# An attention pipeline of four buffers instead of three, with the transposed row maxima and second scores one step later

**Profiler page.** One profiled execution on the slowest core, in us unless ns is written; L12 is line 12 of the kernel. 1 busy time (PEld: TensorE's weight loads), 2 busy tenths in 40 slices (PEclk: granted clock), 3 DMA queues, 4 the chain that ended last, 5 costly groups with the idle time before them and its releaser, 6 DMA issues. The chain is left out here.

```text
span 5053.7 us, 216326 instructions
## 1 busy us (share of the span) xinstructions
PE 4052.0 (80%) x85076; PEld 2954.2 (58%) x85076; DVE 3037.9 (60%) x10848; ACT 2112.7 (42%) x5737; POOL 2990.8 (59%) x4946
## 2 busy tenths in 40 slices
PE   7989977254899888656999998658879988888888
PEld 6776754132566666423777774335547766667766
DVE  4655558432444688786555654853336668877766
ACT  4554446011344455365555554112225543345532
POOL 5666632276454788687555661048876677776620
PEclk9999988555999988656999996879989999999999
DMA  3000002433100122200000002124340000000000
GB/s 91 5 9 18 18 26 57 76 63 54 35 0 0 21 36 36 33 0 1 1 0 14 19 18 51 43 50 76 71 78 10 0 13 16 16 9 0 0 10 25
DMA packets 380466, 138.96 MB, mean 27 GB/s; under 512 B 216486, under 2 KB 373238, under 8 KB 380054
## 3 DMA queue, kind: packets, MB, share of 16 engines
q1 hardware_dynamic: 345430, 107.60, 9.0%
q0 software_dynamic: 34816, 28.34, 3.9%
HBM read 91.46 MB, written 43.85 MB: 27 GB/s over the span
## 5 line engine op out<-in xcount | busy, mean ns | idle before, releaser
L1041 DVE TENSOR_REDUCE rowmax<-ps 128x16 f32<-128x1024 f32 x512 | 626.8, 1224 | 582.4 <-PE ps L678 582.0
L696 PE MATMUL ps<-prob,kT 32*64 32x256 f32 x9216 | 789.4, 411 | 10.3 <-issue 4.3
L721 PE MATMUL ps<-v,probT 64*64 64x64 f32 x36864 | 764.4, 227 | 4.0 <-ACT probT L891 2.5
L891 ACT ACTIVATE probT<-ps 128x1024 f32<-128x1024 f32 x512 | 522.8, 1021 | 536.3 <-PE ps L708 535.8
L721 PEld LDWEIGHTS ps<-v,probT 64*64 64x64 f32 x36864 | 683.3, 140 | 96.1 <-issue 88.1
L678 PE MATMUL ps<-kblock,qT 32*64 32x256 f32 x8192 | 707.3, 414 | 4.2 <-issue 3.8
L585 POOL TENSOR_TENSOR kblock<-kT,key_scale 128x512 f32<-128x512 f32 x576 | 599.3, 1040 | 26.7 <-ACT kT L869 17.2
L561 POOL TENSOR_TENSOR vareps<-moments,eps 128x1 f32<-128x1 f32 x521 | 99.6, 191 | 869.0 <-DVE negmean L1015 869.0
L587 POOL TENSOR_TENSOR prob<-qT,key_scale 128x512 f32<-128x512 f32 x576 | 601.2, 1044 | 0.0
L784 PE MATMUL ps<-consts,xn 128*128 128x128 f32 x576 | 189.3, 329 | 353.2 <-DVE rowmax L1050 202.5
L708 PEld LDWEIGHTS ps<-mT,pick_bf 32*64 32x64 bf16 x16384 | 331.3, 109 | 184.3 <-issue 33.2
(11 more groups left out here) (380 smaller groups left out, 9639.5 us busy)
## 6 DMA issues: line engine op xcount, KB each, us to landing
ctxT<-in_ctxT SPq DMA_DIRECT2D x256, 64.0 KB, 1.9
held<-in_g_w SPq DMA_DIRECT2D x16, 836.0 KB
ctxT<-in_ctxT SPq DMA_DIRECT2D x256, 32.0 KB, 1.8
table<-prob SPq DMA_DIRECT2D x32, 256.0 KB, 2.3
x_dram<-x_res SPq DMA_DIRECT2D x32, 256.0 KB, 2.4
x_res<-x_dram SPq DMA_DIRECT2D x16, 512.0 KB, 6.9
x_res<-in_x SPq DMA_DIRECT2D x8, 512.0 KB, 7.8
x_res<-in_e_w SPq DMA_DIRECT2D x64, 64.0 KB
```

The costliest lines, as they stand in the source:

```text
L696: mm = nc.tensor.matmul(out.rearrange("p (h s) -> p h s", h=GH), k.kT[rows, buf, S * b:S * b + S], k.qblock[rows, buf, :, S * b:S * b + S] ...
L721: mm = nc.tensor.matmul(k.ps_o[S * b:S * b + S, u, S * hh:S * hh + S], k.probT[rows, buf, at:at + S], k.v9[rows, buf, (HD + 1) * h:(HD + 1 ...
L891: nc.scalar.activation(k.probT[:, b4, :], k.s2.rearrange("p c n -> p (c n)"), ACT.Exp).then_inc(soft.did["guard_done" if soft.name == "L1_ ...
L1041: nc.vector.tensor_reduce(spread, heads, AX.X, ALU.max).then_inc(soft.did["max_raw"], 1)
```

**Timings so far.**

| what | value |
|---|---|
| median of 3 | 5037.16 us (5036.87 to 5046.47) |
| profiled execution, its time | 5055.49 us |
| its span | 5053.7 us |
| TensorE matmul busy | 4052.0 us (80%) |
| VectorE busy | 3037.9 us (60%) |
| GpSimd busy | 2990.8 us (59%) |
| ScalarE busy | 2112.7 us (42%) |
| mean granted TensorE clock | 0.888 |

**Task.**

```python
def _L0_attn_ref(x, Wq, Wk, Wv, Wo, bo, Aq, Bq, Ak, Bk, Av, Bv, Ao, Bo):
    ...
    q = _split_heads(_lora_linear(x, Wq, Aq, Bq), b, n)
    k = _split_heads(_lora_linear(x, Wk, Ak, Bk), b, n)
    v = _split_heads(_lora_linear(x, Wv, Av, Bv), b, n)
    attn = jnp.einsum('bhnd,bhmd->bhnm', q, k) * SCALE
    attn = jax.nn.softmax(attn, axis=-1)
    out = jnp.einsum('bhnm,bhmd->bhnd', attn, v)
    out = out.transpose(0, 2, 1, 3).reshape(b, n, c)
    return _lora_linear(out, Wo, Ao, Bo, bias=bo)
...
x = x + _L0_attn_ref(_layernorm(x, axis=-1), L0_attn_Wq, ...)
x = x + _L0_xattn_ref(_layernorm(x, axis=-1), ctx_1024, ctx_1024, 1, ...)
x = x + _L0_ffn_ref(_layernorm(x, axis=-1), ...)
...
```

**Change tried.** The tiles get four buffers and the loop bodies four steps. The maxima of a tile are transposed, and its second scores, exponential, mix and everything behind them done, one step later (back 5 instead of 4, and so on). On TensorE the transpose of the normalised tile no longer stands behind the long list of waits, but only behind its own. The waits for the scores' PSUM banks (`scores_writable`) stand ahead of the mix in attentions that add mask or bias rows (L0_xattn, L1_attn, L2_attn) and behind it in the other softmax attentions; L3_xattn keeps its waits ahead. The pipeline is one step deeper. To make room in SBUF, some tiles of other phases become views of existing ones.

```diff
@@ -289,7 +289,7 @@
 
 
 
-NB = 3
+NB = 4
 CHAINS = [["L0_attn", "L0_xattn"], ["L1_attn", "L1_xattn"], ["L2_attn", "L2_xattn"], ["L3_attn", "L3_xattn", "L3_ffn"]]
 
 
...
@@ -323,17 +323,17 @@
 
 def depth_of(name):
 
-    return {"L1_xattn": 12, "L3_xattn": 10}.get(name, 8)
+    return {"L1_xattn": 13, "L3_xattn": 11}.get(name, 9)
 
 
 def mix_back(name):
 
-    return 6 if name == "L1_xattn" else 5
+    return 7 if name == "L1_xattn" else 6
 
 
 def post_back(name):
 
-    return {"L1_xattn": 9, "L3_xattn": 7}[name]
+    return {"L1_xattn": 10, "L3_xattn": 8}[name]
 
 
 def upto(it, back, ends, count=TILES):
...
@@ -495,27 +495,27 @@
         def step(it, par, ends):
             par += first
             if active(it, 1, ends):
-                passed(c.yv_psum, first + it - 3)
+                passed(c.yv_psum, first + it - NB)
                 passed(did["ctx_loaded"], 32 * upto(it - 1, 1, ends))
...
@@ -594,7 +594,7 @@
                                     ALU.min).then_inc(guarded.did["v_low_done"], 1)
             after(pool, c, "v_high_done", it, 3)
             after(pool, c, "v_low_done", it, 3)
-            after(pool, c, "o_psum", it, 6)
+            after(pool, c, "o_psum", it, 3 + NB)
             nc.gpsimd.tensor_tensor(values(k, b3), heads_of(k.v_low[:, :]), heads_of(k.v_high[:, :]),
                                     ALU.add).then_inc(guarded.did["v_done"], 1)
         if norm is not None:
...
@@ -724,10 +724,24 @@
                                       start=True, stop=True, tile_position=(S * r, S * b))
         return mm
 
+    def values_mixable(mixes, it, mb):
+        if mixes is not None:
+            after(pe, c, "exp_done", it, mb)
+            after(pe, c, "v_done", it, mb)
+            after(pe, c, "on_done", it, mb + 1)
+
+    def scores_writable(score1, score2, it):
+        if score1 is not None:
+            after(pe, c, "max_done", it, 4)
+            after(pe, c, "kblock_done", it, 3)
+        if score2 is not None:
+            after(pe, c, scores_read(c, it, 6), it, 6)
+            after(pe, c, "qblock_done", it, 5)
+
     def step(it, par):
-        b1, b2, b3, b4, b5, b6, b7 = ((par - back) % NB for back in (1, 2, 3, 4, 5, 6, 7))
-        norm, project, score1, score2 = c.part(it, 1), c.part(it, 2), c.part(it, 3), c.part(it, 4)
-        value, turn, out = score1, c.part(it, 6), c.part(it, 7)
+        b1, b2, b3, b5, b7, b8 = ((par - back) % NB for back in (1, 2, 3, 5, 7, 8))
+        norm, project, score1, score2 = c.part(it, 1), c.part(it, 2), c.part(it, 3), c.part(it, 5)
+        value, turn, out = score1, c.part(it, 7), c.part(it, 8)
         turn = turn if turn is not None and turn.projects else None
         out = out if out is not None and out.projects else None
         mixes, mb = c.mixing(it)
...
@@ -737,10 +751,10 @@
         mm = None
         if value is not None or turn is not None or out is not None:
             after(pe, c, values_read(c, it, 4), it, 4)
-            after(pe, c, "y_read", it, 8)
-            after(pe, c, "oT_done", it, 7)
+            after(pe, c, "y_read", it, 9)
+            after(pe, c, "oT_done", it, 8)
         if out is not None:
-            mm = nc.tensor.matmul(k.ps_y, k.oT[:, b7, :], weights(out, 3), start=True, stop=True)
+            mm = nc.tensor.matmul(k.ps_y, k.oT[:, b8, :], weights(out, 3), start=True, stop=True)
         if value is not None:
             source, wv = k.ctxT[:, b3, :] if value.cross else k.xnT[:, b3, :], weights(value, 2)
             if value.softmax:
...
@@ -749,8 +763,8 @@
             else:
                 mm = nc.tensor.matmul(k.ps_v, source[:, 0:P], wv, start=True, stop=True)
         if turn is not None:
-            after(pe, c, "on_done", it, 6)
-            mm = nc.tensor.transpose(k.ps_oT, k.o[:, b6, :], k.ident)
+            after(pe, c, "on_done", it, 7)
+            mm = nc.tensor.transpose(k.ps_oT, k.o[:, b7, :], k.ident)
         if mm is not None:
             mm.then_inc(c.yv_psum, 1)
 
...
@@ -758,33 +772,26 @@
         after(pe, c, "kT_done", it, 3)
         if c.steady is None:
             after(pe, c, "xT_done", it, 2)
-            after(pe, c, "mT_done", it, 5)
+            after(pe, c, "mT_done", it, 6)
         if project is not None:
             if project.cross:
                 after(pe, c, "ctx_loaded", it, 2, each=32)
             nc.tensor.matmul(k.ps_q, weights(project, 0), k.xnT[:, b2, 0:P], start=True, stop=True)
             mm = nc.tensor.matmul(k.ps_k, weights(project, 1),
                                   k.ctxT[:, b2, 0:P] if project.cross else k.xnT[:, b2, 0:P], start=True, stop=True)
-        if mixes is not None:
-            after(pe, c, "exp_done", it, mb)
-            after(pe, c, "v_done", it, mb)
-            if not mixes.projects or not mixes.softmax:
-                after(pe, c, "on_done", it, mb + 1)
-        if score2 is not None:
-            after(pe, c, scores_read(c, it, 5), it, 5)
-        if score1 is not None:
-            after(pe, c, "max_done", it, 4)
-            after(pe, c, "kblock_done", it, 3)
-        if score2 is not None and (score1 is None or score1.did is not score2.did):
-            after(pe, c, "kblock_done", it, 4)
-        if score2 is not None:
-            after(pe, c, "qblock_done", it, 4)
+        early = less is None or any(part is not None and part.added for part in (score1, score2))
+        if less is None:
+            values_mixable(mixes, it, mb)
+            scores_writable(score1, score2, it)
         if norm is not None:
             after(pe, c, "xn_done", it, 1)
             mm = nc.tensor.transpose(k.ps_xT, k.xn[:, b1, :], k.ident)
         if less is not None:
-            after(pe, c, "max_done", it, 4)
-            mm = nc.tensor.matmul(k.ps_mT, top_halves(k.rowmax[:, b4, :]), k.ident_bf[:, :], start=True, stop=True)
+            values_mixable(mixes, it, mb)
+            if early:
+                scores_writable(score1, score2, it)
+            after(pe, c, "max_done", it, 5)
+            mm = nc.tensor.matmul(k.ps_mT, top_halves(k.rowmax[:, b5, :]), k.ident_bf[:, :], start=True, stop=True)
         if mm is not None:
             mm.then_inc(c.front_psum, 1)
 
...
@@ -792,6 +799,8 @@
             for hh in range(HEADS // 2):
                 mm = mix(mixes, (par - mb) % NB, hh)
             mm.then_inc(mixes.did["o_psum"], 1)
+        if not early:
+            scores_writable(score1, score2, it)
         for bk in range(2):
             if score1 is not None and score1.added:
                 add_rows(score1, k.s1, 0, bk)
...
@@ -801,24 +810,24 @@
         if score1 is not None:
             query_scores(score1, b3, low).then_inc(score1.did["low_rows"], 1)
         if score2 is not None:
-            mm = key_scores(score2, b4, high, first=not score2.added)
+            mm = key_scores(score2, b5, high, first=not score2.added)
             if less is not None:
-                after(pe, c, "mT_done", it, 4)
+                after(pe, c, "mT_done", it, 5)
                 for h in range(GH):
-                    mm = less_max(less, b4, h, high)
+                    mm = less_max(less, b5, h, high)
             mm.then_inc(score2.did["first_rows"], 1)
 
         if score1 is not None:
             after(pe, c, "low_rows", it, 3)
             query_scores(score1, b3, high).then_inc(score1.did["s1_psum"], 1)
         if score2 is not None:
-            after(pe, c, "first_rows", it, 4)
-            mm = key_scores(score2, b4, low, first=False)
+            after(pe, c, "first_rows", it, 5)
+            mm = key_scores(score2, b5, low, first=False)
             if less is not None:
                 for h in range(GH):
-                    mm = less_max(less, b4, h, low)
+                    mm = less_max(less, b5, h, low)
             mm.then_inc(score2.did["s2_psum"], 1)
-    c.run(pe, step, depth=8)
+    c.run(pe, step, depth=9)
 
 
 def attention_act(k, act, c):
...
@@ -826,26 +835,26 @@
     nc = k.nc
 
     def step(it, par):
-        b1, b2, b3, b4, b5, b6 = ((par - back) % NB for back in (1, 2, 3, 4, 5, 6))
-        start, norm, project, value, soft, plain, turn = (c.part(it, back) for back in range(7))
+        b1, b2, b3, b5, b6, b7 = ((par - back) % NB for back in (1, 2, 3, 5, 6, 7))
+        start, norm, project, value, soft, plain, turn = (c.part(it, back) for back in (0, 1, 2, 3, 5, 6, 7))
         turn = turn if turn is not None and turn.projects else None
         soft = soft if soft is not None and soft.softmax else None
         plain = plain if plain is not None and plain.name == "L3_xattn" else None
         if turn is not None:
             act.wait_ge(c.yv_psum, it - 2)
...
@@ -884,11 +893,11 @@
         if post is not None:
             buf = (par - back) % NB
             after(act, c, *moment(post.name, "nmr_done", it, back, 1))
-            nc.scalar.activation(k.post[:, buf, :], k.post[:, buf, :], ACT.Identity, scale=k.rstd[:, buf, 1:2],
```

(97 more changed lines are left out.)

19 lines of the change are left out of this document (10 added, 9 removed).

**Estimate beforehand.** TensorE was taken to set the pace in the attention chains, idling mostly ahead of one transpose. Saving 112 us, less 20 for filling and 20 for added waits, gave 72 us less: 4965 us, range 4915 to 5030.

**After the run.** New time over old: 0.972, so faster.

The changed kernel took 4899.15 us (median of four, 4894.26 to 4902.91) beside 5039.39 us before (median of four runs): ratio 0.972, 95% interval 0.9708 to 0.9733, some 140 us less. The profiled execution spans 4898.2 us; TensorE is busy 4007.7 us (82%), VectorE 3203.4 us (65%), and the mean granted clock is 0.889 (0.888 before).

A forecast was written before the change was run, and what follows sets the result against it.

The forecast's parts named there:

- TensorE's one gap is closed by work that needs no maxima: Ahead of the normalised tile's transpose, 353.2 us idle over 576 tiles: transposes and mostly the mix run while VectorE makes maxima.
- 0.29 us of handling the waits remain in each step: TensorE's list of waits ahead of the transpose: 0.29 us per tile stays, as where nothing is late.
- the excess of 0.36 us: TensorE's wait for the row maxima, 0.65 us against 0.29 us; the excess goes on 312 tiles, 112 us saved.
- Filling and draining costs 15 to 20 us: Four chains get one more step to fill and drain, at most 5 us each, some 15 to 20 us in all.
- Two more waits cost 20 us: One or two more waits per step, partly between mix and scores: 0.04 us a tile, some 20 us.
- In the attentions with added rows the transpose alone covers the excess: There only the 0.33 us transpose gets ahead of the waits, about the size of the 0.36 us excess.
- The slower side: Second gap, exponential's wait and filling outweigh the 112 us: sum +23 us, about 5060 us; chance of slower 0.10.
- A second gap between the product and the scores: Slower case: waits between mix and scores cost 0.29 us on 320 tiles, 93 us in place of 20.
- 22 us for ScalarE's exponential taking over the old wait: Slower case: ScalarE's exponential takes over a fifth of TensorE's old wait for the maxima, 22 us.

**Why the forecast had the side and half the size.**

**The main cause: TensorE's order, not the deeper pipeline.** In each step TensorE had a list of waits ahead of its first transpose. Among them was the wait for VectorE's row maxima, which must be taken before the one bank of the first scores is written again; it mostly ended last, and the rest of the list was worked off behind it. Meanwhile TensorE stood still, though it had work that needs no maxima. The change put the transpose of the normalised tile in front of the list in all eight softmax attentions, and in five attentions it put the 1.16 us product of probabilities and values in front of the wait for the maxima too. In L0_attn the idle time per tile fell from 0.43 to 0.08 us. With the deeper pipeline and four buffers but the old order, the kernel took 5061 us, 1.0035 times the time before. With three buffers and no extra step, but the product of probabilities and values ahead of the maxima in all eight softmax attentions, it took 4856 us, 0.9622 times. With that order and the deeper pipeline it took 4885 us, 0.9674 times. The change itself took 4899 us, 0.972 times. So the order makes the whole gain, and the depth takes back 0.35 to 0.5 per cent of the time.

**"TensorE's one gap is closed by work that needs no maxima": right, but not in L1_xattn.** The waits that ended with the maxima fell from 202.5 us to 17.9 us. With the waits put back ahead of the product, in the deep pipeline, they were 170.6 us again and the kernel took 4987 us. In L1_xattn, however, where 61.7 us of the 202.5 us stood, TensorE idles as before (1.19 and 1.18 us per tile), now mostly for other signals.

**"0.29 us of handling the waits remain in each step": wrong, and this is the step that failed.** The forecast took the 0.29 us per tile that the profile shows where nothing was late, called it a fixed price of the list, and counted only the excess of 0.36 us on 312 tiles, 112 us. But the gap is what is left when the queued matmuls run out before the list is through. With the transpose and the product in front, 0.08, 0.05 and 0.09 us per tile are left in L0_attn, L2_xattn and L3_attn, down from 0.43, 0.49 and 0.48 us; had 0.29 us remained in these three, the idle time would be some 42 us larger. Nor is 0.29 us a fixed size: with the deeper pipeline and the old order, L0_attn has 44 gaps of 0.45 us that end with no late signal. In the three attentions with added rows, where only the transpose stands in front, 0.24 to 0.27 us per tile remain, as the forecast had it.

The excess of 0.36 us was itself a mean over unlike attentions. Of the 112 us some 51 us belong to L1_xattn (38 waits of 1.6 us, less 0.29 us each), where nothing was won. The other attentions had 61 us of excess, and their idle time fell by 127 us; over all nine it fell by 128 us. That the term of 112 us came out near this is luck: two errors nearly cancel. A kernel with the waits for the blocks of keys and queries back in front of the maxima's transpose took 4920 us, 0.9752 times the time before against 0.972 with the change; this does not price the handling by itself, as it doesn't tell which wait cost the time.

**What the sum left out: TensorE's busy time.** The steps became 175 us shorter, not 128. The other 47 us are busy time. Some 29 us of it lie in the seven softmax attentions other than L1_xattn, where the busy time fell by 0.05 to 0.08 us per tile. In the step before, the last projection starts at 255.86 and takes 0.39 us, and the transpose starts at 256.84; after, they start at 200.96 and 201.18, so they overlap:

```profile
255.86 0.39 PE L766 MATMUL ps<-xnT,attn_w 128*128 128x128 f32 x2
```

This agrees with the saving, and with the deeper pipeline and the old order L0_attn's busy time stayed at 4.55 us per tile; but the overlap was not tried by itself. Another 20 us or so lie in L1_xattn, where the idle time stayed (1.19 and 1.18 us) and the busy time fell by 0.32 us per tile; there the granted clock is 0.844 in the trace before and 0.927 after. In these two traces the granted clock falls to its lower level of 1.2 GHz 20 and 17 times in this attention, for 126 and 58 us in all. This share was not aimed at, and why it differs was not tried. The traces of the six experiments have 51 to 106 us at that level in this attention, 92 us with the deeper pipeline and the old order, so it does not go with the gain.

**"Filling and draining costs 15 to 20 us": about right.** Between and behind the chains 16 us were added; with the old order the depth added 22 us there, with the product in front everywhere 25 us. **"Two more waits cost 20 us": wrong,** no such gap shows; ahead of the scores only 14.2 us are left in all, on 41 tiles, and they end with the maxima. Together: 112 - 40 = 72 us were forecast, and 175 - 16 = 159 us is what the steps and the chain ends give, beside 155.5 us between the two profiled spans and 140 us between the medians (the profiled execution before was 16 us above its median).

**"In the attentions with added rows the transpose alone covers the excess": right, though the excess was smaller.** In L0_xattn, L1_attn and L2_attn a wait that ended with the maxima lasted 0.44 to 0.45 us, not the mean of 0.65 us. The steps gained 0.23, 0.19 and 0.18 us. TensorE still idles 0.24 to 0.27 us there, because the list stands ahead of the product. With the product first it idles 0.00 us. That is worth 33 us in these three attentions, comparing the change with the three-buffer kernel of that order; the latter wins another 29 us between and behind the chains, and loses some 17 us in the last three attentions.

**The slower side** that the forecast named had two parts. A second gap between the product and the scores did not come: the list is handled while the 64 short matmuls of the product run. Its other part, 22 us for ScalarE's exponential taking over the old wait, did: 21.6 us of TensorE's waits now end with it, 20.3 us of them in L3_ffn, where hardly any did before. The step of L3_ffn became 0.39 us shorter all the same.

The Trainium skill, "Perfetto Trace Analysis", section Optimization Strategy, says of a consistent bubble on the engine that should be saturated that it can mean too little SBUF or PSUM for the next tile, as in the buffer count. Here the SBUF side of that did not hold: going from three buffers to four, with the deeper pipeline and the order kept, took 1.0035 times the time. The same section's advice, to look for ways to make the dependency start sooner, is near to what helped, with the difference that here the independent work was drawn in front of the dependency. In the steps shown the maxima came no sooner: they were ready 2.69 us after the start of the reduction, and 1.80 us before the change.

**Not tried.** By the program only the reduction reads the bank of the first scores, and in the step of L0_attn read before the change it ended at 255.82; the signal that TensorE waits for came with the last subtraction, at 256.39. A wait for the reduction alone would have been met 0.57 us earlier.

**What to carry to other kernels.**

When the busiest engine waits at one place in each step, look first at which of its next instructions need none of the signals, and put those ahead of the waits; a late signal and the handling of a long list are then covered together. Try the order without the extra pipeline stage before adding one: here depth cost 16 to 25 us around the four chains, and a single-buffered bank is waited for whatever the depth. When forecasting, don't take the gap seen with met waits as a floor; it depends on how much work is queued in front of the list. And don't spread one mean over unlike stages: one attention with waits of 1.6 us made up nearly half of the excess.

**What was unexpected of the hardware.**

**VectorE's small operation became up to five times longer.** The subtraction of the rounded maxima (128x16, SBUF to SBUF) took 0.18 us in L0_attn before (at 255.85) and 1.02 us after (at 200.91), while GpSimd's product from 200.85 to 201.89 ran beside it. The groups of the page after and before:

```profile
L1057 DVE TENSOR_TENSOR rowmax<-rowmax 128x16 f32<-128x16 f32 x512 | 218.8, 427 | 17.6
```

```profile
L1047 DVE TENSOR_TENSOR rowmax<-rowmax 128x16 f32<-128x16 f32 x512 | 114.2, 223 | 17.6
```

Sorted by GpSimd's state in the trace after, the 245 that start during one of its two 1.04 us products average 0.70 us, and the other 267 average 0.18 us. Before, only 93 started during such a product (0.37 us on average). In the four kernels where TensorE's product of probabilities and values stands ahead of the wait for the maxima, 226 to 287 of the 512 start so, in the four others 78 to 115; the shorter step goes with it. VectorE's busy time rose by 165 us for the same work. In the step shown it cost nothing, as the maxima were still ready 0.38 us before the scores began. The Trainium skill, "Trainium Architecture — The Big Picture", section "What this means for kernel authors", says that VectorE and GpSimd share a pair of SBUF ports under an exclusive lock, not a split of bandwidth; the trace agrees in kind, as the operation ends together with GpSimd's (201.93 and 201.89), and 231 of the 245 end within 0.06 us of it.

**One step in four is slower.** In L0_attn the four steps of a body took 4.51, 4.42, 4.46 and 4.83 us on average; with the product of probabilities and values first and three buffers the three took 4.50, 4.56 and 4.54 us. In the stretch looked at, the slow step has a gap of 0.28 to 0.30 us ahead of the subtraction of the maxima. The longer body alone doesn't do it: with four steps and the old order they took 4.93, 5.09, 5.09 and 4.93 us, and the three steps of the kernel before differed as well (4.98, 4.84 and 5.13 us). The cause was not tried.
